# Spreading the value matmuls of an attention phase over its slots, and moving two DMA issues ahead

## The chip, the cores and the metric

One NeuronCore of a Trainium2 chip runs the whole program. The metric is the device time of one execution in microseconds: 2837.36 us as the median of three runs (2836.67 to 2837.53). All durations below are from one execution that the hardware profiler recorded.

## The reference

x has 16 rows (batch) of 512 positions and 512 features. Two layers follow one another, everything in float32.

```python
# layer 0: softmax attention, 16 heads of 32, per batch row
xn = layer_norm(x);  q, k, v = xn @ Wq + bq, xn @ Wk + bk, (xn @ Wv + bv) * mask
att = softmax over positions m of (q . k + mask bias)      # 512 x 512 for each head
y = att @ v
h = silu(layer_norm(y) * (1 + scale) + shift) @ Wout + bout;  x = x + h
# layer 1: linear attention, 8 heads of 64: softmax of q over features, of k over
# positions, y = q @ (k^T v), then the same modulation, silu, projection and residual
```

## The kernel before

The program has two phases. The attention phase makes q, k, v and the weighted values y of layer 0 for all 16 batch rows and stores y to DRAM. The projection phase does everything else. The change touches the attention phase alone.

**Steps.** A batch row b has 16 heads in four groups of four, g = 0 to 3. One pass (b) is four steps (b, g), and the middle passes are a loop. A step holds 16 scores tiles of 128 x 512, that is four heads times four tiles mt of 128 key positions. Every scores tile is computed twice: once with queries on the partitions, for the row maximum (`max_scores`, L506, then VectorE's `maximum`, L879), and once with keys on the partitions and the maximum subtracted inside the matmul, for the exponential (`exp_scores`, L521, then ScalarE's exp, L745, into `probs`).

**Slots.** A step has 16 slots k. In slot k TensorE does exponential tile e = k - 3 of its own step (so e = 13, 14, 15 fall into slots 0, 1, 2 of the next step), the maximum tiles of the *next* step in slots 0 to 10 (one or two in each), and quarters of the projections for two steps ahead: q in slots 0 to 3, k in slots 4 to 7 (every step), v in slots 8 to 11 and 13 to 15 (g = 0 and 3), transposes of the next row's x in slots 8, 9, 11, 13 (g = 1). In g = 2, slots 8 to 15 hold no projection. A projection quarter is three matmuls of 128 x 512. So slots 0 to 7 are dense on TensorE, and the others are thinner.

**Blocks.** `weigh_values(b, g, mt)` (L532) multiplies the four heads' probabilities of tile mt with v. It is four heads side by side on 32 columns of the array each, accumulated over mt into `y_bank`. `sum_probs` (L546) does the same with a column of ones on `probs_sum`, which GpSimd adds up over mt (L284). ScalarE's `copy_y` moves `y_bank` to `y_stage` after tile mt = 3, and SyncE's `store_y` sends it to DRAM. Tile mt = 0 of the next step waits for that copy. Each group of such matmuls between two ordinary ones is called a block below.

**Waits.** Two PSUM banks alternate for the maxima and two for the exponentials: `max_scores(m)` waits until VectorE has read tile m - 2, `exp_scores(k)` until ScalarE has finished tile k - 2. `transpose_max` (L512, slot 12) waits for all 16 maxima. The first `max_scores` of a step waits for `stack_in`: seven DMAs that put q and k of that group (high and low parts, mask rows) into `q_stack` and `k_stack`. ScalarE issues the high parts (L726, two DMAs of 256 KB for q and two for k), SyncE the low parts (`stack_low`, L327, one of 256 KB each). The first `exp_scores` of a step waits for `shift_in`: the maxima, sent as two rows by SyncE (`shift_rows`, L333). `load_x` (L393) is 1024 KB and is not needed before the next pass. Each engine runs its instructions strictly in the written order, SyncE too.

Of the kernel before, what the change touches and what calls it, by code (L numbers as in the profile page):

```python
# [30 lines left out]
TT = T // P  # L31
# [3 lines left out]
NG = KT  # L35
# [69 lines left out]
def attention_phase(nc, shared, x, mask, mask1, norm_w, norm_b, q_w, q_b, k_w, k_b, v_w, v_b, cond, films, b_vectors,  # L105
# [3 lines left out]
    B = x.shape[0]  # L109
    with ExitStack() as ctx:  # L110
# [97 lines left out]
        def uses_of(g, last):  # L208
            u = []
            if not last or g < NG - 2:  # L210
                u += ["q", "k"]
            if g == 0:
                u += ["v2"]
            if g == 1 and not last:
                u += [f"x{tt}" for tt in range(TT - 1)]
            if g == NG - 1 and not last:
                u += ["v0"]
            if not last or g < NG - 1:
                u += ["m"]
            if g == 1 and not last:  # L220
                u += [f"x{TT - 1}"]
            if g == 0:
                u += ["v3"]
            if g == NG - 1 and not last:
                u += ["v1"]
            return u
# [21 lines left out]
        def use(b, g, what, last=False):  # L248

            n = len(FIRST_USES) + sum(len(uses_of(h, last)) for h in range(g)) + uses_of(g, last).index(what)  # L250
            return n, b * USES + n

        def step_of(b, g):
            return b * NG + g
# [36 lines left out]
        def _(sp):  # L291
# [30 lines left out]
            def mask_rows(b, g):  # L322
                sp.dma_start(k_stack[96:98, g, :, :].bitcast(F32),
                             mb_dram[b].unsqueeze(1).broadcast_to([2, HG, T])).then_inc(stack_in[g], DMA)

            def stack_low(n, g):
                sp.dma_start(stack_rows(n, LOW_ROW[n], g), stage[n][:, 1, :].bitcast(F32)).then_inc(stack_in[g], DMA)  # L327

            def shift_rows(b, g, count):

                sp.wait_ge(work_read, count)
                for part in range(2):
                    sp.dma_start(q_stack[ROWS_MAX + part:ROWS_MAX + part + 1, g, :, :].bitcast(F32),  # L333
                                 shift[:, part, :].bitcast(F32)).then_inc(shift_in[g], DMA)
# [31 lines left out]
            def step(b, g, last=False, first=False):  # L366
                if not last or g < NG - 2:
                    s_b, s_g = (b, g + 2) if g + 2 < NG else (b + 1, g + 2 - NG)
                    if not (first and g + 2 < NG):

                        sp.wait_ge(exp_full, SLOTS * (step_of(b, g) - 1))
                    mask_rows(s_b, s_g)
                if not last or g < NG - 2:
                    sp.wait_ge(work_read, use(b, g, "q", last)[1] + 1)
                    stack_low("q", s_g)

                if not last or g < NG - 2:
                    sp.wait_ge(work_read, use(b, g, "k", last)[1] + 1)
                    stack_low("k", s_g)
                if not (first and g == 0):  # L380
                    store_y(b, g - 1) if g else store_y(b - 1, NG - 1)
                if g == 0 and not first:
                    store_sums(b - 1)
                if not last or g < NG - 1:
                    n_b, n_g = (b, g + 1) if g + 1 < NG else (b + 1, 0)
                    shift_rows(n_b, n_g, use(b, g, "m", last)[1] + 1)
                if g == 2 and not last and not (type(b) is int and b + 2 >= B):

                    sp.wait_ge(work_full, use(b, 1, f"x{TT - 1}")[1] + 1)
                    load_x(b + 2)  # L390

            def load_x(b):
                sp.dma_start(x_sb[:, :, :], x[b].rearrange("(t p) d -> p t d", p=P)).then_inc(x_in, DMA)  # L393

            def store_y(b, g):
                sp.wait_ge(y_read, step_of(b, g) + 1)

                sp.dma_start(yT_dram[b].rearrange("(j g l) t -> g j l t", j=HG, g=NG)[g], y_stage[:, g % 2, :]).then_inc(y_stored[g % 2], DMA)

            def store_sums(b):  # L400
                sp.wait_ge(sums_read, b + 1)
                for j in range(HG):
                    sp.dma_start(sums_dram[b][NG * j:NG * j + NG, :], sums_stage[DH0 * j:DH0 * j + NG, :]
                                 ).then_inc(sums_stored, DMA)
# [4 lines left out]
            for g in range(NG):  # L409
                step(0, g, first=True)  # L410
# [52 lines left out]
        def _(pe):  # L463
# [50 lines left out]
            def exp_scores(b, g, k, first=False):  # L514

                mt, j = k // HG, k % HG
                if k == 0:
                    pe.wait_ge(shift_in[g], 2 * DMA * (b + 1))
                if not (first and k < 2):
                    pe.wait_ge(exp_done, SLOTS * step_of(b, g) + k - 1)  # L520
                pe.matmul(exp_bank[k % 2][:, :], k_stack[0:ROWS_EXP, g, j, mt * P:(mt + 1) * P],  # L521
                          q_stack[0:ROWS_EXP, g, j, :], start=True, stop=True).then_inc(exp_full, 1)

            def weigh_values(b, g, mt):

                s = step_of(b, g)
                pe.wait_ge(exp_done, SLOTS * s + HG * (mt + 1))
                pe.wait_ge(v_done, TT * b + mt + 1)
                if mt == 0 and not (type(s) is int and s == 0):
                    pe.wait_ge(y_read, s)  # L530
                for j in range(HG):
                    last = pe.matmul(y_bank[DH0 * j:DH0 * (j + 1), :],  # L532
                                     v_sb[:, mt, P * j + DH0 * g:P * j + DH0 * (g + 1)],
                                     probs[:, mt, j, :], start=(mt == 0), stop=(mt == TT - 1))
                last.then_inc(pv_done, 1)

            def sum_probs(b, g):

                s = step_of(b, g)
                pe.wait_ge(probs_added, (TT - 1) * (s + 1))  # L540
                if type(s) is int and s == 0:
                    pe.wait_ge(film_step, 2)
                if g == 0 and not (type(b) is int and b == 0):
                    pe.wait_ge(sums_read, b)
                for j in range(HG):
                    last = pe.matmul(sums_bank[DH0 * j:DH0 * (j + 1), :], head_sel[:, g, :],  # L546
                                     probs_sum[:, j, :], start=(g == 0), stop=(g == NG - 1))
                last.then_inc(sums_full, 1)
# [33 lines left out]
            for i, m in enumerate((mask_full, mb1_full)):  # L582
                for tt in range(TT):
                    last = pe.transpose(max_bank[1][:, (i * TT + tt) * B:(i * TT + tt + 1) * B], m[:, tt * P:(tt + 1) * P],
                                        ident[0:B, 0:B])
            last.then_inc(cols_made, 1)
            pe.wait_ge(cond_act, 1)
            for ct in range(CT):
                last = pe.transpose(y_bank[:, ct * B:(ct + 1) * B], cond_rows[:, ct * P:(ct + 1) * P], ident[0:B, 0:B])
# [12 lines left out]
            for i, what in enumerate("qk"):  # L602
# [7 lines left out]
                for g in range(NG):  # L610
                    last = pe.transpose(exp_bank[i][:, g * P:(g + 1) * P], full_bias[:, i, g * P:(g + 1) * P], ident[:, :])
# [29 lines left out]
            def exp_slot(b, g, e, first=False):  # L641

                exp_scores(b, g, e, first)
                before = (b, g - 1) if g else (b - 1, NG - 1)
                if e == 5 and not first:
                    weigh_values(*before, 2)
                    weigh_values(*before, 3)
                    sum_probs(*before)
                if e == 8:
                    weigh_values(b, g, 0)  # L650
                    weigh_values(b, g, 1)

            def step(b, g, last=False, first=False):
                banks = {}
# [46 lines left out]
                step(B - 1, g, last=True)  # L701
            for e in range(SLOTS - LAG, SLOTS):
                exp_slot(B - 1, NG - 1, e)
            weigh_values(B - 1, NG - 1, 2)
            weigh_values(B - 1, NG - 1, 3)
            sum_probs(B - 1, NG - 1)


# [1 line left out]
        def _(act):  # L710
# [26 lines left out]
            def exp(b, g, k, first=False):  # L737
                mt, j = k // HG, k % HG
                s = step_of(b, g)
                act.wait_ge(exp_full, SLOTS * s + k + 1)  # L740
                if j == 0 and not first:

                    act.wait_ge(pv_done, TT * (s - 1) + mt + 1)
                    act.wait_ge(probs_added, (TT - 1) * (s - 1) + max(mt, 1))
                act.activation(probs[:, mt, j, :], exp_bank[k % 2][:, :], ACT.Exp).then_inc(exp_done, 1)  # L745
# [46 lines left out]

            def exp_slot(b, g, e, first=False):
                exp(b, g, e, first)
                if e == 5 and not first:
                    copy_y(*((b, g - 1) if g else (b - 1, NG - 1)))
                if e == 8 and g == 0 and not first:
                    copy_sums(b - 1)
# [1003 lines left out]
```

## Time and profile before

| | |
|---|---|
| profiled execution / its span | 2837.53 us / 2835.7 us |
| median of three runs | 2837.36 us |
| attention phase, projection phase | about 0 to 1590 us, 1590 to 2836 us |
| busy in the span: TensorE, VectorE, GpSimd, ScalarE | 2684.1 (95%), 1822.6 (64%), 1343.5 (47%), 1228.2 us (43%) |
| max_scores, exp_scores (L506, L521) on TensorE | 426.6 us, 422.5 us, 1024 each |
| weigh_values (L532), sum_probs (L546) | 2048 and 512 instructions, 247.7 and 66.7 us |
| exp on ScalarE (L745), maximum on VectorE (L879) | 596 ns and 687 ns each |
| GpSimd's sum (L284) | 4.6 us each, three per step |

Matmuls are pipelined: 128 x 512 ones start 0.235 us apart though each is shown 0.40 us long. So the distance from start to start says what a matmul costs, and an idle time shown as 0.3 us is a loss of more than that.

### The profile page before, as it was taken

Reading aid. Unit: us, or ns where it says so; the run is one execution under the profiler, and the core shown is the slowest. Engines: PE = TensorE matmul, PEld = TensorE weight load, DVE = VectorE, ACT = ScalarE, POOL = GpSimd, SP = SyncE. Lnnn points to the kernel's source line nnn. Section 1 sums busy time; section 2 is a strip of 40 time slices with the busy share of each in tenths; the row PEclk is TensorE's granted clock in tenths of the full one; section 3 lists DMA queues with packets and bytes.
Section 4 is the critical chain, followed back from the end, with each engine's and each line's share of the span. In section 5 each row is a group of like instructions: output and inputs, shape, how many; then the busy total and the mean of one; then the engine's idle time right before and its main releaser. Section 6 shows DMA issues by size and latency. Waiting matters only on the chain. (4 is left out here: it accounts for less than half of the span.)

```text
span 2835.7 us, 43874 instructions
## 1 busy us (share of the span) xinstructions
PE 2684.1 (95%) x13890; PEld 1951.8 (69%) x13890; DVE 1822.6 (64%) x3276; ACT 1228.2 (43%) x2040; POOL 1343.5 (47%) x598
## 2 busy tenths in 40 slices
PE   6899999999999999999999689999999999999997
PEld 3565566556655665566555468888888888888886
DVE  4666666666666666666665566777676677666673
ACT  2455555555555555555555423333333333333332
POOL 0365655655666565556566323433333333433332
PEclk9999999999999999999999799999999999999999
DMA  7555656665666566656654411111111111111100
GB/s 181 123 95 95 94 80 94 94 96 78 94 97 98 74 97 98 96 78 96 95 83 69 147 35 49 49 49 45 48 49 45 36 46 41 49 49 35 47 30 30
DMA packets 114915, 211.44 MB, mean 75 GB/s; under 512 B 12408, under 2 KB 14508, under 8 KB 114876
## 3 DMA queue, kind: packets, MB, share of 16 engines
q1 hardware_dynamic: 78012, 143.81, 21.7%
q10 hardware_dynamic: 36864, 67.13, 17.8%
q8 instruction: 22, 0.36, 0.1%
q14 instruction: 17, 0.14, 0.0%
HBM read 74.87 MB, written 34.18 MB: 38 GB/s over the span
## 5 line engine op out<-in xcount | busy, mean ns | idle before, releaser
L879 DVE TENSOR_REDUCE negmax<-max_bank 128x1 f32<-128x512 f32 x1024 | 684.5, 687 | 333.6 <-PE max_bank L506 329.4
L745 ACT ACTIVATE probs<-exp_bank 128x512 f32<-128x512 f32 x1024 | 591.9, 596 | 564.2 <-PE exp_bank L521 469.0
L284 POOL TENSOR_TENSOR probs_sum<-probs_sum,probs 128x2048 f32<-128x2048 f32 x126 | 580.6, 4608 | 86.2 <-ACT probs L745 83.8
L284 POOL TENSOR_TENSOR probs_sum<-probs 128x2048 f32<-128x2048 f32 x63 | 287.9, 4570 | 587.0 <-ACT probs L745 587.0
L506 PE MATMUL max_bank<-k_stack,q_stack 98*128 98x512 f32 x1024 | 426.6, 418 | 27.6 <-DVE negmax L879 22.8
L521 PE MATMUL exp_bank<-q_stack,k_stack 100*128 100x512 f32 x1024 | 422.5, 424 | 23.1 <-ACT probs L745 22.5
L506 PEld LDWEIGHTS max_bank<-k_stack,q_stack 98*128 98x128 f32 x1024 | 195.2, 191 | 149.0 <-issue 58.5
L521 PEld LDWEIGHTS exp_bank<-q_stack,k_stack 100*128 100x128 f32 x1024 | 193.6, 190 | 127.6 <-ACT probs L745 73.1
L1500 POOL TENSOR_TENSOR sT_lo<-silu,sT_hi 128x512 fp32r<-128x512 f32 x128 | 172.8, 1370 | 175.8 <-DVE sT_hi L1615 175.8
L532 PE MATMUL y_bank<-probs,v_sb 128*32 128x512 f32 x2048 | 247.7, 602 | 0.0
L1281 PE MATMUL b_work<-ident,area 128*128 128x128 f32 x1536 | 192.8, 281 | 23.8 <-DMA b_sums<-sums_scratch 12.0
L1255 PE MATMUL b_work<-b_wout_hi,sT_hi 128*128 128x512 f32 x512 | 201.7, 394 | 9.6 <-issue 5.1
L1281 PEld LDWEIGHTS b_work<-ident,area 128*128 128x128 f32 x1536 | 175.9, 145 | 37.9 <-DVE area L1584 13.0
L1255 PE MATMUL b_work<-b_wout_lo,sT_hi 128*128 128x512 f32 x512 | 201.1, 393 | 0.0
L1255 PE MATMUL b_work<-b_wout_hi,sT_lo 128*128 128x512 f32 x512 | 200.9, 392 | 0.0
L1495 POOL TENSOR_TENSOR rstd_y<-var_eps_y,b_minus_half 128x4 f32<-128x4 f32 x32 | 32.7, 1022 | 333.6 <-DVE var_eps_y L1579 333.6
L1615 DVE CAST sT_hi<-silu 128x512 fp32r<-128x512 f32 x128 | 102.2, 820 | 103.5 <-ACT silu L1440 103.5
L1479 ACT ACTIVATE area<-area 128x512 f32<-128x512 f32 x64 | 40.4, 632 | 275.0 <-POOL area L1545 275.0
L1440 ACT ACTIVATE silu<-b_work,film_b,film_a 128x512 f32<-128x512 f32 x128 | 93.0, 775 | 128.7 <-PE b_work L1281 101.5
L874 DVE TENSOR_TENSOR v_sb<-work_bank,v_bias 128x512 f32<-128x512 f32 x64 | 44.2, 691 | 153.8 <-PE work_bank L489 153.8
L1515 POOL TENSOR_TENSOR result<-area,row_out 128x512 f32<-128x512 f32 x64 | 83.1, 1308 | 125.2 <-DMA out_x<-result 125.2
L532 PEld LDWEIGHTS y_bank<-probs,v_sb 128*32 128x32 f32 x2048 | 53.7, 109 | 123.6 <-issue 121.1
(203 smaller groups left out, 5308.6 us busy)
## 6 DMA issues: line engine op xcount, KB each, us to landing
q_stack<-q_stage ACTq DMA_DIRECT2D x128, 256.0 KB
k_stack<-k_stage ACTq DMA_DIRECT2D x128, 256.0 KB
x_sb<-in_x SPq DMA_DIRECT2D x16, 1024.0 KB, 5.4
q_stack<-q_stage SPq DMA_DIRECT2D x64, 256.0 KB
k_stack<-k_stage SPq DMA_DIRECT2D x64, 256.0 KB
yT_scratch<-y_stage SPq DMA_DIRECT2D x64, 256.0 KB
area<-yT_scratch SPq DMA_DIRECT2D x16, 1024.0 KB, 5.3
area<-in_x SPq DMA_DIRECT2D x64, 256.0 KB, 2.8
```

What stands on the lines that cost most here:

```text
L284: eng.tensor_tensor(probs_sum[:, :, :], so_far, probs[:, mt, :, :], ALU.add).then_inc(probs_added, 1)
L506: pe.matmul(max_bank[m % 2][:, :], q_stack[0:ROWS_MAX, g, j, nt * P:(nt + 1) * P], k_stack[0:ROWS_MAX, g, j, :], start=True, stop=True).th ...
L521: pe.matmul(exp_bank[k % 2][:, :], k_stack[0:ROWS_EXP, g, j, mt * P:(mt + 1) * P], q_stack[0:ROWS_EXP, g, j, :], start=True, stop=True).th ...
L532: last = pe.matmul(y_bank[DH0 * j:DH0 * (j + 1), :], v_sb[:, mt, P * j + DH0 * g:P * j + DH0 * (g + 1)], probs[:, mt, j, :], start=(mt == ...
L745: act.activation(probs[:, mt, j, :], exp_bank[k % 2][:, :], ACT.Exp).then_inc(exp_done, 1)
L879: dve.tensor_reduce(negmax[:, m:m + 1], max_bank[m % 2][:, :], AXX, ALU.max, negate=True).then_inc(max_done, 1)
L1255: last = pe.matmul(out, lhs(a, kt), rhs(c, kt), start=(kt == 0 and a + c == 0), stop=(kt == KT - 1 and a == 1))
L1281: last = pe.transpose(out[:, i * P:(i + 1) * P], src(i), ident[:, :])
L1440: act.activation(silu[:, kt % SILUS, :], bank(u), ACT.Silu, scale=film_columns(film_a[film], kt, row), bias=film_columns(film_b[film], kt, ...
L1500: pool.tensor_tensor(sT_lo[:, kt, :], silu[:, kt % SILUS, :], sT_hi[:, kt, :].bitcast(F32), ALU.subtract).then_inc(sT_lo_done, 1)
L1515: pool.tensor_tensor(result[:, tt, :], x_sb[:, tt, :], rows["out1"][:, :], ALU.add).then_inc(result_biased, 1)
L1615: dve.tensor_copy(sT_hi[:, kt, :], silu[:, kt % SILUS, :]).then_inc(sT_hi_done, 1)
```

## The change

In the order of TensorE, the blocks of a step move. Before: after exponential tile 5 one block with mt = 2 and mt = 3 and the sums of the previous step, and after tile 8 one block with mt = 0 and mt = 1 of the step itself. Now: mt = 3 of the previous step after tile 2, mt = 0, 1, 2 of the step after tiles 6, 10, 14, and the previous step's sums after tile 7, each on its own. ScalarE's `copy_y` moves from after tile 5 to after tile 2. On SyncE the store of y goes ahead of the low part of k, and in g = 2 the load of x goes ahead of the shift rows.

```diff
@@ sync engine, step @@
                     stack_low("q", s_g)
+                if not (first and g == 0):
+                    store_y(b, g - 1) if g else store_y(b - 1, NG - 1)
                 if not last or g < NG - 2:
                     sp.wait_ge(work_read, use(b, g, "k", last)[1] + 1)
                     stack_low("k", s_g)
-                if not (first and g == 0):
-                    store_y(b, g - 1) if g else store_y(b - 1, NG - 1)
                 if g == 0 and not first:
                     store_sums(b - 1)
+                if g == 2 and not last and not (type(b) is int and b + 2 >= B):
+                    sp.wait_ge(work_full, use(b, 1, f"x{TT - 1}")[1] + 1)
+                    load_x(b + 2)
                 if not last or g < NG - 1:
                     n_b, n_g = (b, g + 1) if g + 1 < NG else (b + 1, 0)
                     shift_rows(n_b, n_g, use(b, g, "m", last)[1] + 1)
-                if g == 2 and not last and not (type(b) is int and b + 2 >= B):
-                    sp.wait_ge(work_full, use(b, 1, f"x{TT - 1}")[1] + 1)
-                    load_x(b + 2)
@@ tensor engine, exp_slot @@
                 exp_scores(b, g, e, first)
                 before = (b, g - 1) if g else (b - 1, NG - 1)
-                if e == 5 and not first:
-                    weigh_values(*before, 2)
-                    weigh_values(*before, 3)
+                if e in (6, 10, 14):
+                    weigh_values(b, g, (e - 6) // 4)
+                if e == 2 and not first:
+                    weigh_values(*before, TT - 1)
+                if e == 7 and not first:
                     sum_probs(*before)
-                if e == 8:
-                    weigh_values(b, g, 0)
-                    weigh_values(b, g, 1)
@@ tensor engine, after the last step @@
-            weigh_values(B - 1, NG - 1, 2)
-            weigh_values(B - 1, NG - 1, 3)
+            weigh_values(B - 1, NG - 1, TT - 1)
             sum_probs(B - 1, NG - 1)
@@ scalar engine, exp_slot @@
                 exp(b, g, e, first)
-                if e == 5 and not first:
+                if e == 2 and not first:
                     copy_y(*((b, g - 1) if g else (b - 1, NG - 1)))
```

TensorE in a step with g = 2, from behind exponential tile 5 to tile 13. The four heads of one mt are "x4". Before:

```order
L532 MATMUL y_bank<-probs,v_sb 32x512 x8
L546 MATMUL sums_bank<-probs_sum,head_sel 32x512 x4
L506 MATMUL max_bank<-k_stack,q_stack 128x512
L521 MATMUL exp_bank<-q_stack,k_stack 128x512
L506 MATMUL max_bank<-k_stack,q_stack 128x512 x2
L521 MATMUL exp_bank<-q_stack,k_stack 128x512
L506 MATMUL max_bank<-k_stack,q_stack 128x512
L521 MATMUL exp_bank<-q_stack,k_stack 128x512
L532 MATMUL y_bank<-probs,v_sb 32x512 x8
L521 MATMUL exp_bank<-q_stack,k_stack 128x512
L512 MATMUL work_bank<-ident,negmax 16x128
L521 MATMUL exp_bank<-q_stack,k_stack 128x512 x4
```

The same place now, from exponential tile 6 on (its first row):

```order
L521 MATMUL exp_bank<-q_stack,k_stack 128x512
L532 MATMUL y_bank<-probs,v_sb 32x512 x4
L506 MATMUL max_bank<-k_stack,q_stack 128x512 x2
L521 MATMUL exp_bank<-q_stack,k_stack 128x512
L546 MATMUL sums_bank<-probs_sum,head_sel 32x512 x4
L506 MATMUL max_bank<-k_stack,q_stack 128x512
L521 MATMUL exp_bank<-q_stack,k_stack 128x512 x2
L512 MATMUL work_bank<-ident,negmax 16x128
L521 MATMUL exp_bank<-q_stack,k_stack 128x512
L532 MATMUL y_bank<-probs,v_sb 32x512 x4
L521 MATMUL exp_bank<-q_stack,k_stack 128x512 x3
L506 MATMUL max_bank<-k_stack,q_stack 128x512
```

The block of twelve (L532 x8 with L546 x4) and the block of eight are gone, and three blocks of four stand here. The blocks with mt = 2 and mt = 3 now lie in slots 1 and 5 of the next step, among projections.

SyncE in the same step (`mask_bias_scratch` is the mask row DMA of the step's start), before:

```order
L327 DMA q_stack<-q_stage 32x4x512
L327 DMA k_stack<-k_stage 32x4x512
L398 DMA yT_scratch<-y_stage 4x32x512
L333 DMA q_stack<-shift 1x16x128 x2
L393 DMA x_sb<-in_x 128x4x512
L323 DMA k_stack<-mask_bias_scratch 2x4x512
```

and now:

```order
L327 DMA q_stack<-q_stage 32x4x512
L398 DMA yT_scratch<-y_stage 4x32x512
L327 DMA k_stack<-k_stage 32x4x512
L393 DMA x_sb<-in_x 128x4x512
L333 DMA q_stack<-shift 1x16x128 x2
L323 DMA k_stack<-mask_bias_scratch 2x4x512
```

The y store moved ahead of the low part of k (L327 on `k_stack`), and the load of x ahead of the two shift rows (L333).

## Rows read from the trace of the kernel before

**Rows 1.** Stretches of the span: length, busy time per engine (instructions), TensorE's granted clock, DMA share, GB/s.
```profile
80.00:1590.00 1510.00, 1431.39 (x7190) 894.23 (x7188) 938.73 (x1590) 788.91 (x1355) 885.75 (x219) 0.99 0.58 88
792.40:795.80 3.40, 1.86 (x12) 0.99 (x10) 1.70 (x4) 2.75 (x6) 2.31 (x1) 1.00 0.18 66
795.80:799.20 3.40, 3.40 (x9) 2.63 (x10) 1.09 (x3) 1.59 (x3) 3.33 (x1) 0.53 0.03 7
```

**Rows 2.** Waits of TensorE, 100 to 1590 us: total us, times, longest.
```profile
PE exp_bank L521 <- ACT probs L745: 22.5, 56, 0.7
PE max_bank L506 <- DVE negmax L879: 17.4, 36, 3.2
PE work_bank L496 <- DVE xT_lo L860: 12.6, 15, 0.9
```

**Rows 3.** TensorE in order of time, a step with g = 2: start, us, what.
```profile
804.90 0.39 PE L506 MATMUL max_bank<-k_stack,q_stack 98*128 98x512 f32 x1
805.21 0.52 PE L521 MATMUL exp_bank<-q_stack,k_stack 100*128 100x512 f32 x1
...
807.90 0.40 PE L521 MATMUL exp_bank<-q_stack,k_stack 100*128 100x512 f32 x1
808.23 1.92 PE L532 MATMUL y_bank<-probs,v_sb 128*32 128x512 f32 x16
809.97 1.04 PE L546 MATMUL sums_bank<-probs_sum,head_sel 128*32 128x512 f32 x8
810.95 0.50 PE L506 MATMUL max_bank<-k_stack,q_stack 98*128 98x512 f32 x1
811.29 0.39 PE L521 MATMUL exp_bank<-q_stack,k_stack 100*128 100x512 f32 x1
811.52 0.39 PE L506 MATMUL max_bank<-k_stack,q_stack 98*128 98x512 f32 x1
812.23 0.50 PE L506 MATMUL max_bank<-k_stack,q_stack 98*128 98x512 f32 x1 [0.32 <-DVE negmax L879]
...
817.20 0.98 PE L521 MATMUL exp_bank<-q_stack,k_stack 100*128 100x512 f32 x2 [0.34 <-ACT probs L745]
818.39 0.50 PE L521 MATMUL exp_bank<-q_stack,k_stack 100*128 100x512 f32 x1 [0.20 <-ACT probs L745]
```

**Rows 4.** TensorE in order of time, the next step, g = 3.
```profile
829.00 0.39 PE L521 MATMUL exp_bank<-q_stack,k_stack 100*128 100x512 f32 x1
...
843.00 0.40 PE L521 MATMUL exp_bank<-q_stack,k_stack 100*128 100x512 f32 x1
```

**Rows 5.** TensorE in order of time, the step before, g = 1.
```profile
783.32 0.39 PE L521 MATMUL exp_bank<-q_stack,k_stack 100*128 100x512 f32 x1
...
795.76 0.59 PE L521 MATMUL exp_bank<-q_stack,k_stack 100*128 100x512 f32 x1 [0.70 <-ACT probs L745]
```

**Rows 6.** ScalarE in order of time, same step as rows 3.
```profile
808.59 1.21 ACTq L726 DMA_DIRECT2D k_stack<-k_stage  x2
809.91 0.60 ACT L745 ACTIVATE probs<-exp_bank 128x512 f32<-128x512 f32 x1 [1.35 <-issue]
```

**Rows 7.** SyncE's DMA issues in that step.
```profile
812.86 0.61 SPq L327 DMA_DIRECT2D k_stack<-k_stage  x1
...
817.28 1.23 SPq L333 DMA_DIRECT2D q_stack<-shift  x2
818.78 0.41 SPq L393 DMA_DIRECT2D x_sb<-in_x  x1
```

**Rows 8.** DMA queues, 809.9 to 814.1 us: packets, MB, share of 16 engines.
```profile
q10 hardware_dynamic: 273, 0.51, 103.8%
q1 hardware_dynamic: 9, 0.00, 0.3%
```

**Rows 9.** DMA queues, 814.1 to 816.4 us.
```profile
q1 hardware_dynamic: 151, 0.28, 96.5%
```

**Rows 10.** DMA queues, 819.6 to 823.4 us.
```profile
q1 hardware_dynamic: 536, 1.06, 75.1%
```


## The prediction

> **What bounds the kernel now.** I read the stretches first. In the attention phase TensorE is busy for 1431 of 1510 us, VectorE for 939, ScalarE 789, GpSimd 886, DMA 0.58 of its time, at a mean granted clock of 0.99 [rows 1]. So TensorE's own stream sets the length, wherever it does not wait. The projection phase is not changed and only slides. Then the waits of TensorE: ScalarE's exponentials 22.5 us, VectorE's maxima 17.4, the low parts of x 12.6 [rows 2]. Last the order of time of one step of each kind, since a wait costs more than its idle time. Ordinary matmuls start 0.235 us apart (811.29 to 811.52), and after a block or a wait the second one starts 0.34 after the first (810.95 to 811.29) [rows 3].
>
> I cut each step from the start of exponential tile 5 to that of tile 13 (slot 8 to slot 0 of the next step). This segment is 12.44 us for g = 1, 10.49 for g = 2, 14.00 for g = 3 [rows 3 to 5], and g = 0 is like g = 3, as both hold 24 matmuls of v. The rest of a step is the dense part.
>
> **What a block costs.** Start to start, weighing and sums take 1.74 us for four rounds of four heads' half passes (808.23 to 809.97), 0.435 a round. One mt is two rounds, and so are the sums. The block after tile 5 has six rounds, 2.61 us, and from tile 5 to the second matmul behind it 3.39 us pass (807.90 to 811.29) [rows 3]. Without it there would be 0.47. So 2.92 us, and 0.31 are for going in and out. A lone mt or sum has not been seen in this trace. Its price lies between 0.87 (nothing for in and out) and 1.3 us (the same overhead and half as much again). I take 0.87 + 0.31 = 1.18, since the nearest row is a block with the same neighbours. Before there are two blocks in a step, now five. That is 3 x 0.31 = 0.93 us more per step, 59 us over 63 steps. It is paid unless it falls where TensorE waits anyway.
>
> **Segments now.** Each loses four rounds (mt = 2 and 3), 1.74 us, and gains one overhead, 0.31, as three blocks stand there instead of two. So 1.43 us go, and the waits change.
>
> g = 3 and g = 0: the new block after tile 10 (slot 13) stands right ahead of the second v tile and covers the wait for VectorE's v that comes there now (about 0.6 us with its re-entry). 14.00 - 1.43 - 0.6 = 12.0.
>
> g = 2, from tile 5 at zero. Two chains bound it: a maximum tile follows two earlier at 1.28 us or more (810.95 to 812.23) and an exponential tile two earlier at 1.19 or more (817.20 to 818.39) [rows 3]. Maximum 12 at 0.24, tile 6 at 0.47, block, maximum 13 at 1.78, 14 at 2.12. Tile 7 would come at 2.36 but needs tile 5's exponential, which starts 2.01 after tile 5 because ScalarE first issues the two k DMAs (808.59 for 1.21 us, exponential at 809.91) [rows 6]. It takes 0.60, so tile 7 is at 2.66. The long block used to cover this. Sums, maximum 15 at 4.0, tile 8 at 4.3, 9 at 4.6. The transpose of the maxima needs maximum 15 read, at 5.3, a wait of about 0.5 that the old second block covered. Tile 10 at 5.5, block, 11 at 6.8, 12 at 7.15. Tile 13 needs tile 11, 6.8 + 1.19 = 8.0. So 10.49 becomes 8.0. VectorE's low part of k and the maxima behind it were what TensorE waited for at 812.23. They now come earlier, with less in front.
>
> g = 1: 12.44 - 1.43 = 11.0, and the waits. The wait of the fourth x transpose is covered by the block after tile 10. New are one at maximum 12 (VectorE is behind there with the normalisation), one at the maxima's transpose, and one of about 1 us at tile 13, behind ScalarE's high part of x. I come to 10.4, from 9.8 (VectorE has caught up) to 11.0 (waits as now).
>
> Together the segments shorten by 2.0 + 2.5 + 2.0 + 2.0 = 8.5 us in a pass of four steps.
>
> **The dense part now.** Two blocks per step stand in slots 1 and 5, where TensorE is full. 2 x 1.18 = 2.36. One small wait goes: tile 3 starts 0.31 after its neighbour (804.90 to 805.21) [rows 3], behind ScalarE's q DMAs, and its re-entry is another 0.1, together 0.18. The block in slot 5 covers it. 2.18 x 4 = 8.7 us per pass. So the moves on TensorE alone end at +0.2 us per pass: what the thin slots give up, the dense ones take.
>
> **The DMAs.** The engines are full while q and k parts move: ScalarE's queue has 103.8% of 16 engines from 809.9 to 814.1, and SyncE's has 0.3%, though it issued k's low part at 812.86. Then that part runs alone with 96.5% until 816.4 [rows 7 to 9]. So k's low part lands some 8.5 us after tile 5 however early it is issued. The next step's first maximum tile needs it. Before, that was at 10.8 in g = 2, 2.3 us later. Now it would be at 8.3. Also the y store now comes ahead of k's low part in the queue. I put its part of the engines at 0.4 us (0 if it fits between q and k, 1.0 if it delays k by as much as a 256 KB part shares). So the tile waits to about 8.9, 0.6 us, in g = 2 alone, since the others reach that tile at 10.7 or later. In g = 2 the load of x, 1.06 MB at 75.1% of the engines from 819.6 to 823.4 [rows 10], now runs ahead of the shift rows in the same queue: from 8.9 to some 12.7, rows there at 13.5. Tile 0 needs them. It comes 15 matmuls and one block (4.7 us) after the first maximum tile, at 13.7. I count nothing, with 0 to 1.5 us as bounds. Issues were at 812.86, 817.28 and 818.78 [rows 7]. The earlier copy and store of y are late for nobody: mt = 0 comes four tiles after the copy.
>
> **The clock.** TensorE runs at 1.2 GHz from 795.8 to 799.2 (0.53), after a stretch of g = 1 in which it was busy 1.86 of 3.40 us [rows 1]. By the mean of 0.99 over 1510 us these falls cost about 15 us. Now g = 1 has a block in that stretch, but g = 2 ends in waits of about 0.6 and 0.6 us. I leave the falls as they are, with -15 us as the other bound.
>
> **The sum.** Per pass +0.2 + 0.6 = +0.8 us, over 15 passes +12. From the profiled execution's 2837.5 (the median is 0.2 less) this gives 2849.
>
> **A rule against the change.** ScalarE's and SyncE's queues were served one after the other in the rows (103.8% and 0.3%) [rows 8]. If they shared instead, the 1 MB would press on k's high part. The Trainium skill, page DMA: Bandwidth & Descriptors, section Queues, rings and completion order, has each engine go round-robin between its queues, packet by packet. By that rule the load of x would also share with the end of k's high part. With k's parts 6.5 us long and x issued 3.0 us after tile 5 it could hold k back by some 0.4 us more, 6 us in all, 2855. This trace does not agree with it. Since 2855 lies within the forecast's own range, it gets 0.05 of the forecast's chance below.
>
> **Rivals.**
> Heavy DMA: the load of x holds the shift rows beyond tile 0 by 1 to 1.5 us in 14 passes, on top of the sum, 2863 to 2870. For it: one queue, 1 MB in front. Against: 0.2 us of slack by my count and ring order for k. 0.15.
> Balance with a better clock: the sum stands but the falls go, 2849 - 13 = 2836. For it: g = 1's two long idle times are split. Against: g = 2 is now as thin. 0.22, which is also where a change that does nothing in sum would end.
> Faster: in the thin slots VectorE and ScalarE catch up behind the short blocks, so that of my new waits (0.3, 0.5, 0.6 in g = 2; 0.4, 0.6, 1.0 in g = 1) half go, 1.5 us per pass or more, as tile 13 no longer ends either segment. It decides from 0.8 us per pass on. 2849 - 22 = 2827, and 2814 with a better clock. Against it: the 1.19 us chain of two banks is a floor. 0.27.
> The forecast, slower by waits that stay and blocks that are paid, has 0.36, with 2843 to 2863 as its own range.
>
> **Chances.** This kernel's runs can tell 0.2% (5.7 us) from no change. Faster 0.27, within 0.2% 0.22, slower 0.36 + 0.15 = 0.51. Range 2820 to 2869: it leaves out the better clock with all waits gone, and the heavy end.
>
> **What would show it.** TensorE's weighing should start at five places a step, 1.18 us each with neighbours. Segments should measure 12.0, 10.4, 8.0, 12.0. In g = 2 the first maximum tile waits for the DMA on k_stack. In the chain of waits ScalarE's share rises, and that of v and of x's low part goes. If lone blocks cost 0.9, the time is 30 us or more lower, and if the clock's row in the stretches shows 1.00, it is 13 lower. I would be wrong altogether if waits that I took for fixed (tiles 7 and 13) are gone.

## The result, and the profile after

The changed kernel takes 2916.06 us in the median of four runs (2910.99 to 2922.12), the kernel before 2837.45 beside it. The ratio is 1.027, interval 1.026 to 1.029. It is slower, as forecast, but by 79 us and not by 12, and outside the range that was given. The profiled execution took 2913.82 us, its span is 2912.0.

The stretches of the changed kernel: the attention phase, the stretch ahead of the first maximum tile that follows g = 2 in one pass, and the one behind it (length, busy time of TensorE, its loads, VectorE, ScalarE, GpSimd, then the granted clock, DMA share, GB/s).

```profile
80.00:1665.00 1585.00, 1498.55 (x7189) 883.63 (x7188) 940.13 (x1590) 779.50 (x1355) 884.52 (x219) 0.97 0.53 84
849.00:852.40 3.40, 1.09 (x3) 0.34 (x3) 0.00 (x0) 1.68 (x3) 3.32 (x2) 0.93 1.05 142
853.40:860.30 6.90, 6.90 (x23) 3.74 (x23) 2.30 (x4) 1.19 (x2) 1.95 (x1) 0.61 0.11 38
```

The phase ends some 75 us later. TensorE's granted clock over it is 0.97 where it was 0.99 [rows 1]. TensorE is busy for 1.09 of 3.40 us, and after it the clock is 0.61 over 6.9 us, where before it was 0.53 over 3.4 us.

The waits of TensorE in the phase (total us, times, longest):

```profile
PE max_bank L506 <- DMA k_stack<-k_stage: 37.3, 16, 2.7
PE exp_bank L521 <- ACT probs L743: 23.1, 50, 0.7
PE work_bank L512 <- DVE xT_lo L858: 8.2, 15, 0.6
PE work_bank L512 <- DVE negmax L877: 5.6, 17, 0.4
PE max_bank L506 <- DVE negmax L877: 3.1, 5, 2.1
```

Against [rows 2], VectorE's maxima hold TensorE for 3.1 us at L506 where it was 17.4, and v's and the low part of x's waits are gone from their places or shorter (8.2 for 12.6, now at the transpose of the maxima). What is new is the first row: 37.3 us, in every pass once, for the DMA that brings k's parts. The same step with g = 2 as in [rows 3], TensorE in order of time, from tile 5 on:

```profile
841.70 0.40 PE L521 MATMUL exp_bank<-q_stack,k_stack 100*128 100x512 f32 x1
...
842.50 1.06 PE L532 MATMUL y_bank<-probs,v_sb 128*32 128x512 f32 x8
...
844.43 0.51 PE L521 MATMUL exp_bank<-q_stack,k_stack 100*128 100x512 f32 x1 [0.20 <-ACT probs L743]
844.87 1.06 PE L546 MATMUL sums_bank<-probs_sum,head_sel 128*32 128x512 f32 x8
...
847.15 0.28 PE L512 MATMUL work_bank<-ident,negmax 128*16 128x128 f32 x1 [0.32 <-DVE negmax L877]
...
850.05 0.49 PE L521 MATMUL exp_bank<-q_stack,k_stack 100*128 100x512 f32 x1 [0.45 <-ACT probs L743]
852.94 0.79 PE L506 MATMUL max_bank<-k_stack,q_stack 98*128 98x512 f32 x1 [2.40 <-DMA k_stack<-k_stage]
853.53 0.63 PE L489 MATMUL work_bank<-xT_hi,wq_hi 128*128 128x512 f32 x1
853.95 0.63 PE L489 MATMUL work_bank<-xT_lo,wq_hi 128*128 128x512 f32 x1
```

Tile 5 is at 841.70 and tile 13 at 850.05. The first maximum tile could start right behind it and starts at 852.94, 11.2 us after tile 5. After it the projection's matmuls start 0.42 us apart (853.53, 853.95) and not 0.235: the clock is at 1.2 GHz.

SyncE's issues in that step (start, us, what), to be held against [rows 7]:

```profile
839.10 0.63 SPq L398 DMA_DIRECT2D yT_scratch<-y_stage  x1
843.87 0.61 SPq L327 DMA_DIRECT2D k_stack<-k_stage  x1
844.75 0.41 SPq L393 DMA_DIRECT2D x_sb<-in_x  x1
848.09 1.20 SPq L333 DMA_DIRECT2D q_stack<-shift  x2
```

And the DMA queues from 843.4 to 849.3 us (packets, MB, share of 16 engines):

```profile
q10 hardware_dynamic: 288, 0.52, 59.1%
q1 hardware_dynamic: 254, 0.49, 47.3%
```

ScalarE's queue, with k's high parts, has 59.1% of the engines in this stretch, and 47.3% went to SyncE's, where [rows 8] had 103.8% and 0.3%. Shorter stretches tell more. From 844 to 845 us, and from 847 to 849.2 us:

```profile
q10 hardware_dynamic: 73, 0.12, 85.3%
q1 hardware_dynamic: 50, 0.10, 26.2%
...
q1 hardware_dynamic: 119, 0.22, 83.9%
q10 hardware_dynamic: 33, 0.06, 22.7%
```

In the first, SyncE's queue holds about a quarter of the engines. That is the y store, since k's low part was issued only at 843.87. ScalarE's queue has the others. In the second it is the other way round: a quarter is still busy with k's high parts, and k's low part has begun on the rest. So the store keeps four engines from k's high parts first, and these then keep the same share from k's low part.

### The profile page after: what moved, and what is told of

Its sections match the earlier page's. It is cut to its first block and busy times, and to the rows that moved or that the text cites. A ratio compares the mean times of both kernels' runs of the same rounds, so it can differ in the third digit from the quotient of the medians.

```text
span 2912.0 us, 43874 instructions
## 1 busy us (share of the span) xinstructions
PE 2748.6 (94%) x13890; PEld 1938.7 (67%) x13890; DVE 1823.8 (63%) x3276; ACT 1218.8 (42%) x2040; POOL 1342.1 (46%) x598
## 5 line engine op out<-in xcount | busy, mean ns | idle before, releaser
L506 PE MATMUL max_bank<-k_stack,q_stack 98*128 98x512 f32 x1024 | 446.8, 440 | 50.8 <-DMA k_stack<-k_stage 40.8
L521 PE MATMUL exp_bank<-q_stack,k_stack 100*128 100x512 f32 x1024 | 416.2, 418 | 23.7 <-ACT probs L743 23.1
L506 PEld LDWEIGHTS max_bank<-k_stack,q_stack 98*128 98x128 f32 x1024 | 195.7, 193 | 324.9 <-issue 183.3
L532 PE MATMUL y_bank<-probs,v_sb 128*32 128x512 f32 x2048 | 286.7, 633 | 0.7 <-ACT probs L743 0.7
L1464 ACT ACTIVATE area<-area,kmax 128x512 f32<-128x512 f32 x64 | 46.1, 720 | 196.4 <-DVE kmax L1639 196.2
L1568 DVE BATCH_NORM_STATS2 b_stats<-area 128x6 f32<-128x512 f32 x192 | 126.7, 680 | 0.0
## 6 DMA issues: line engine op xcount, KB each, us to landing
x_sb<-in_x SPq DMA_DIRECT2D x16, 1024.0 KB, 10.4
```

Of the source, the lines that this page charges most:

```text
L506: pe.matmul(max_bank[m % 2][:, :], q_stack[0:ROWS_MAX, g, j, nt * P:(nt + 1) * P], k_stack[0:ROWS_MAX, g, j, :], start=True, stop=True).th ...
L532: last = pe.matmul(y_bank[DH0 * j:DH0 * (j + 1), :], v_sb[:, mt, P * j + DH0 * g:P * j + DH0 * (g + 1)], probs[:, mt, j, :], start=(mt == ...
L1568: last = dve.bn_stats(stats[:, tt, :], src[:, tt, :])
```

## The experiments

Each kernel was compared with the kernel before on the same chip. The ratio is that of the medians, with its 95% interval.

**Both moves on SyncE taken back.** The blocks stay spread.

```diff
 # against the changed kernel: y store behind k's low part, load of x behind the shift rows
-                store_y(...)
                 if ...: sp.wait_ge(work_read, use(b, g, "k", last)[1] + 1); stack_low("k", s_g)
+                store_y(...)
-                if g == 2 ...: load_x(b + 2)
                 shift_rows(...)
+                if g == 2 ...: load_x(b + 2)
```

> The changed kernel with both moves on SyncE taken back: the y store is again issued behind k's low part, the load of x behind the shift rows. The blocks of matmuls and the copy of y stay moved. In the changed kernel TensorE waited 37 us (16 times, up to 2.7) for the DMA on k_stack in g = 2, and its clock fell for 6.8 us in every pass. Theory Y (the y store ahead of k's parts in the queue holds k back) and theory X (the 1 MB load of x shares the engines with k's parts) both expect that wait to go to 0.6 us a pass or less, under 10 us in all. If the longer clock falls come from that wait (theory C), they go back to what they were before the change or vanish, and the time is 2830 to 2850 us. If the falls come from the spread blocks themselves (theory B), they stay, and the time is about 2875.

Measured: 2841.22 us, ratio 1.001 (1.000 to 1.002). Its stretch of the phase, and its waits:

```profile
100.00:1540.00 1440.00, 1399.38 (x6904) 838.37 (x6902) 910.25 (x1550) 745.13 (x1297) 858.63 (x213) 1.00 0.56 90
```

```profile
PE exp_bank L521 <- ACT probs L743: 23.0, 50, 0.7
...
PE max_bank L506 <- DMA k_stack<-k_stage: 3.7, 15, 0.4
```

So 75 of the 79 us come from SyncE's order. The wait for k's parts is 3.7 us in all, 0.25 in each of 15 passes, and the clock is 1.00: there are no falls between 100 and 1540 us at all, where the kernel before has 0.99. Theory C holds here, theory B (the blocks make the clock fall) is out.

**Only the load of x put back, and only the y store put back.**

```diff
 # x_undone, against the changed kernel
-                if g == 2 ...: load_x(b + 2)
                 shift_rows(...)
+                if g == 2 ...: load_x(b + 2)
 # y_undone, against the changed kernel
-                store_y(...)
                 if ...: sp.wait_ge(work_read, use(b, g, "k", last)[1] + 1); stack_low("k", s_g)
+                store_y(...)
```

> The changed kernel with the load of x put back behind the shift rows, and the y store left ahead of k's low part. Theory Y: the wait on k_stack stays at about 2.4 us a pass, the time at 2900 to 2916. Theory X: the wait goes, and the time falls to 2830 to 2850 as with both taken back.

> The changed kernel with the y store put back behind k's low part, and the load of x left ahead of the shift rows. Theory Y: the wait on k_stack goes, and the time is 2830 to 2855 (the y store, now behind the load of x or next to it, matters to nobody). Theory X: the wait stays at about 2.4 us a pass, and the time at 2900 or more.

Measured: with the load of x put back, 2916.39 us, 1.028 (1.026 to 1.030). With the y store put back, 2844.11 us, 1.002 (1.001 to 1.003). The waits of the first and of the second:

```profile
PE max_bank L506 <- DMA k_stack<-k_stage: 37.1, 15, 3.2
```

```profile
PE max_bank L506 <- DMA k_stack<-k_stage: 4.0, 15, 0.5
...
PE exp_bank L521 <- DMA q_stack<-shift: 1.1, 2, 0.8
```

The y store alone does it. The load of x, on which I had built the slowest rival, makes tile 0 wait for the shift rows twice, 1.1 us in all. Theory X is out.

**Only the two moves on SyncE**, on the kernel before.

```diff
 # against the kernel before
+                store_y(...)
                 if ...: sp.wait_ge(work_read, use(b, g, "k", last)[1] + 1); stack_low("k", s_g)
-                store_y(...)
+                if g == 2 ...: load_x(b + 2)
                 shift_rows(...)
-                if g == 2 ...: load_x(b + 2)
```

> The kernel before with only the two moves on SyncE. Its first maximum tile of the next step comes 10.8 us after tile 5 in g = 2, in the changed kernel it would have come at 8.7. If k's parts land at about 11 us after tile 5, as in the changed kernel, both theories expect a wait of 0.2 to 1 us a pass and 2840 to 2855 us. If the time is the same as before within 0.2%, then the moves on SyncE cost nothing unless the segment is short. Above 2860 would mean that they cost something by themselves.

Measured: 2884.16 us, 1.017 (1.015 to 1.018). This is above both theories' range. By what was written down, above 2860 means that the moves cost something by themselves, without a shorter segment.

```profile
PE max_bank L506 <- DMA k_stack<-k_stage: 14.0, 12, 1.5
```

```profile
100.00:1540.00 1440.00, 1360.12 (x6709) 854.25 (x6708) 884.91 (x1512) 734.03 (x1263) 835.26 (x209) 0.97 0.55 88
```

The wait was 14.0 us and thus of the size expected. But the time rose by 46, and the clock went from 0.99 to 0.97, which was in no expectation. Two points of clock over 1440 us are about 29 us, and with the wait of 14 that is 43 of the 46.

**The y store cut into four.** Why does a store of 256 KB hold k's parts back by more than 2 us? In the kernel before it ran alone for a while (stretch 816.4 to 818.5, same columns as above):

```profile
816.40:818.50 2.10, 1.56 (x6) 0.63 (x4) 0.56 (x2) 1.81 (x4) 1.83 (x2) 1.00 0.25 87
```

The DMA share is 0.25 at 87 GB/s: four of 16 engines' worth. The Trainium skill, page DMA: Bandwidth & Descriptors, section Why a DMA increments its semaphore by 16 and not by 1, says that a transfer runs on the largest number of engines up to 16 that divides the slowest dimension of both sides. The store's target is 4 x 32 x 512, so four. The trace agrees, with 0.25. The stores of k's parts are 32 x 4 x 512, and they fill the engines [rows 8, 9].

```diff
 # store_y of the changed kernel, one DMA of 4 x 32 x 512; the waits on y_stored count four times as many
-                sp.dma_start(yT_dram[b].rearrange("(j g l) t -> g j l t", j=HG, g=NG)[g], y_stage[:, g % 2, :])
+                for j in range(HG):
+                    sp.dma_start(yT_dram[b].rearrange("(j g l) t -> g j l t", j=HG, g=NG)[g][j],
+                                 y_stage[DH0 * j:DH0 * (j + 1), g % 2, :])
```

> The changed kernel, with each y store cut into four DMAs of 32 rows (one per head) in the same place of SyncE's order, ahead of k's low part. While the y store of the kernel before ran alone, the DMA engines were busy for 0.26 of 16 engines' time: theory N (narrow) says that it runs on four engines only, keeps those busy for 2.7 us and makes k's parts late on just those, while the same 256 KB over all 16 engines would cost 0.7 us. It expects the wait on k_stack to fall from 37 us to 15 or less, and the time to 2840 to 2865 us. Theory Q (a place in the queue ahead of k's low part costs by the bytes or by the DMAs issued, whatever their shape) expects the wait to stay at 30 us or more and the time at 2900 or more.

Measured: 2841.88 us, 1.001 (1.000 to 1.002).

```profile
PE max_bank L508 <- DMA k_stack<-k_stage: 6.4, 15, 0.6
```

```profile
854.58 1.93 SPq L399 DMA_DIRECT2D yT_scratch<-y_stage  x4
859.33 0.61 SPq L327 DMA_DIRECT2D k_stack<-k_stage  x1
```

The same bytes in the same place of the order, 1.93 us of issuing for 0.63, and the wait falls from 37.3 to 6.4 us, the time by 74. Theory N holds. It is the width of the store. k's parts use all 16 engines [rows 8, 9], and four of these had the y store in front.

The same cut on the kernel with only SyncE's moves:

> The kernel before with only the two moves on SyncE (2884 us, 14 us of waits for k_stack, up to 1.5) and each y store cut into four DMAs of 32 rows. If the cost of the moves is the narrow y store ahead of k's low part, the wait goes to under 3 us, the clock has as few falls as before, and the time is within 0.3% of the kernel before, 2831 to 2847. If the load of x ahead of the shift rows has its own cost with these blocks, it stays above 2850.

Measured: 2834.61 us, 0.9985 (0.9976 to 0.9995), with no wait on k_stack left among the longer ones. All 46 us of that kernel were the narrow store's.

**The y store behind k's low part in g = 2 alone.**

```diff
 # against the changed kernel
-                if not (first and g == 0):
+                if g != 2 and not (first and g == 0):
                     store_y(b, g - 1) if g else store_y(b - 1, NG - 1)
                 if ...: sp.wait_ge(work_read, use(b, g, "k", last)[1] + 1); stack_low("k", s_g)
+                if g == 2:
+                    store_y(b, g - 1)
```

> The changed kernel with the y store put back behind k's low part in the steps with g = 2 alone, ahead of it in the others. If the late k part is paid only where the step's segment is short (g = 2), as the waits of the trace say, this gives what putting it back everywhere gave, 2840 to 2850 us, with under 6 us of wait on k_stack. If y stores of the other steps cost something too, it lies between that and 2916, at 2870 or so.

Measured: 2851.23 us, 1.005 (1.003 to 1.006), with 5.7 us of wait for k_stack. The wait is as expected, and the time is 1 us above the expected range. Nearly all of the loss sits in g = 2. The 7 us above the kernel with the store put back everywhere (the intervals of the two just touch) are not explained. One of its 15 waits was of 2.0 us.

**A pause without a DMA.** Does the clock fall because TensorE waited, or because the DMA engines were crowded? The kernel is the one with both moves taken back (2841 us), with this added.

```diff
 # scalar engine, behind exponential tile 13 of g = 2
+                    if g == NG - 1 and k == 0 and not last:
+                        for i in range(4):
+                            if not (type(b) is int and b == 0 and i == 0):
+                                act.wait_ge(pause, 4 * b + i)
+                            act.activation(junk[:, :], v_bias[:, 0:D // 2], ACT.Copy).then_inc(pause, 1)
 # tensor engine, ahead of the first maximum tile
+                        if g == NG - 1 and k == 0:
+                            pe.wait_ge(pause, 4 * b + 4)
```

> The changed kernel with both moves on SyncE taken back (2841 us, no wait for k_stack above 0.5 us, granted clock 1.00 in the phase), plus a pause that has nothing to do with DMA: in every pass, ahead of the first maximum tile after g = 2, TensorE waits until ScalarE has done four extra copies of 128 x 256 into an unused tile, one after the other. That is about 2 us of idle TensorE, 30 us over 15 passes. Theory C (the clock falls after such a wait, whatever ends it) expects half-speed stretches of 3.4 to 6.8 us in most passes as in the changed kernel, and 2890 to 2920 us. Theory D (the falls come with the crowded DMA engines) expects no falls and 2871 us, up to 2880.

Measured: 2909.47 us, 1.025 (1.023 to 1.027).

```profile
PE max_bank L508 <- ACT junk L810: 37.9, 15, 2.5
PE exp_bank L523 <- ACT probs L747: 20.2, 37, 0.7
```

```profile
100.00:1540.00 1440.00, 1368.57 (x6577) 813.48 (x6577) 871.66 (x1488) 733.99 (x1297) 820.12 (x205) 0.97 0.54 86
```

The wait is 37.9 us, and the time rose by 68. The clock is 0.97, as in the changed kernel. Theory C holds: at least 30 us of the loss come from the clock that falls with the wait, and no wait for a DMA is needed for it. The pause also took the place of other waits, of nearly all of the 3.7 us for k_stack and of 2.8 of the 23.0 for exponentials. With these counted, the clock's share is about 36 us.

**The second block split**, on the kernel before, with SyncE's order of before. This was to see whether the good half of the change can be had alone.

```diff
                 if e == 8:
                     weigh_values(b, g, 0)
+                if e == 10:
                     weigh_values(b, g, 1)
```

> The kernel before with one edit: its second block (mt = 0 and 1 after tile 8) is split, mt = 0 stays after tile 8, mt = 1 goes after tile 10. SyncE's order is that of before. One more block in a step costs 0.31 us, 20 us over 64 steps. It stands where TensorE waits now: for v in g = 0 and 3 (0.57 each with re-entry), for the low part of x in g = 1 (1.1), for exponentials in g = 2 (0.6). So 2.8 us less waiting and 1.2 more overhead in a pass, -1.6 us, -25 us over 15.5 passes. Theory C (the clock falls after stretches of waiting in g = 1) adds -14 us, since the stretch is filled: 2797 to 2812. If the falls stay, 2810 to 2822. If blocks cost more than they cover, 2840 or more.

Measured: 2805.15 us, 0.989 (0.987 to 0.991).

```profile
PE exp_bank L521 <- ACT probs L746: 21.0, 39, 0.8
PE max_bank L506 <- DVE negmax L880: 17.5, 36, 3.2
```

```profile
100.00:1540.00 1440.00, 1392.13 (x7027) 860.35 (x7025) 920.77 (x1570) 774.84 (x1331) 886.63 (x219) 1.00 0.60 91
```

Two waits of before are gone, the one for x's low part (12.6 us in [rows 2]) and the one for v:

```profile
PE work_bank L489 <- DVE v_sb L874: 9.8, 31, 0.3
```

And the clock is 1.00. This is inside the range that theory C gave.

**And the sums of g = 2 later.**

```diff
                 if e == 5 and not first:
                     weigh_values(*before, 2)
                     weigh_values(*before, 3)
+                if e == (7 if g == 2 else 5) and not first:
                     sum_probs(*before)
```

> As the kernel with the second block split, and in g = 2 the sums alone move from after tile 5 to after tile 7, where the fourth-last maxima wait for VectorE now (0.69 us with re-entry) for 0.31 us more overhead. So 0.2 to 0.4 us less in a pass, 3 to 6 us in all, against the kernel with the split alone. If the maxima wait elsewhere instead, it is the same or 5 us more.

Measured: 2797.76 us, 0.986 (0.984 to 0.987), 7.4 us less than with the split alone, somewhat more than the 3 to 6 us expected.

```profile
PE max_bank L506 <- DVE negmax L881: 9.5, 21, 3.2
```

The maxima's wait went from 17.5 to 9.5 us. This kernel is 1.4% faster than the one before, and the fastest of all.

## Why the prediction was wrong

**What a block costs: right.** I took 1.18 us for a lone block. In the changed kernel (g = 1, start and us) it is:

```profile
822.37 0.39 PE L521 MATMUL exp_bank<-q_stack,k_stack 100*128 100x512 f32 x1
822.69 1.07 PE L546 MATMUL sums_bank<-probs_sum,head_sel 128*32 128x512 f32 x8
823.68 0.50 PE L506 MATMUL max_bank<-k_stack,q_stack 98*128 98x512 f32 x1
824.03 0.40 PE L521 MATMUL exp_bank<-q_stack,k_stack 100*128 100x512 f32 x1
```

From tile 7 at 822.37 to the second matmul behind the block at 824.03 it is 1.66, less 0.47 for two ordinary ones, 1.19.

**The segments: right within 0.4 us.** Forecast 8.0 for g = 2 and measured 8.35 (841.70 to 850.05). The waits stand where I put them: tile 7 for ScalarE (844.43), the maxima's transpose (847.15), tile 13 (850.05, idle 0.45). In g = 1 it was 10.4 forecast, and 818.78 to 828.92 is 10.1. In g = 3 and g = 0 it was 12.0 forecast, and 12.1 measured (868.10 to 880.23, 892.90 to 905.02). The dense part is right too: from tile 13 to the next step's tile 5 it takes 12.78 us (828.92 to 841.70), where before it took 10.61 (818.39 to 829.00) [rows 3, 4], 2.17 more for a forecast of 2.18.

With SyncE's moves taken back, the kernel is 2.6 us slower than before. That this is near the forecast's +3 us for the moves on TensorE (0.2 in each of 15 passes) is in part luck: the 2.6 hold a gain from the clock that the +3 did not have. By the forecast's own 15 us for the falls, the moves cost some 17 us without it.

**When k's parts land: the step that failed.** I wrote that the y store's part of the engines is 0.4 us, at most 1.0, and that the first maximum tile after g = 2 waits to 8.9 us after tile 5. It waited to 11.2. I priced the store by its bytes, as if it were spread over all 16 engines. It runs on four, and is about 3 us long there (256 KB at 87 GB/s). The row that could have told me was in the trace of before: a DMA share of 0.25 while the store ran alone. The cut into four, at the same place, took the cost away, so the width is shown to be the cause. It also matters that the shorter segment of g = 2, which I had right, removed the slack that had hidden late k parts. With the longer segment the same moves cost 14 us of waits and not 37.

**One queue after the other: read from a row that could not show it.** I read 103.8% and 0.3% [rows 8] as the engines serving ScalarE's queue first. In the kernel before the low part was issued at 812.86, 1.2 us before the high parts were through at 814.1. Even the 8 KB of shift rows take 1.9 us from issue to landing, so it had probably no packets to send before the high parts were done, and there was nothing to share. That part is argued from the rows and was not tested. In the changed kernel both queues had work. From 844 to 845 us the y store moved 0.10 MB in 1 us, no less than the 87 GB/s that it has alone, though k's high parts were in the other queue. From 847 to 849.2 us k's high parts kept a quarter of the engines, though k's low part was in the other queue. So the 59.1% and 47.3% are no proof of two queues taking turns on one engine. They look like engines that each finish what came first, in whichever queue it stands. The rows do not name the engines, so this is inferred from the shares. By the Trainium skill, page DMA: Bandwidth & Descriptors, section Queues, rings and completion order, each engine goes round-robin between its queues, packet by packet. These rows do not agree with it over the length of a store of 3 us.

**The load of x: right.** I counted nothing for it. Measured 1.1 us of waits in all (y store put back). The rival built on it (heavy DMA) had 1 to 1.5 us in each of 14 passes, and did not happen.

**The clock: the second failure, and of the same size.** I left the falls as they were, with -15 us as the only other bound. I had no case in which they grow. They fell away when the blocks were spread (1.00, both moves taken back), as my rival had it, and came back larger when the wait stood in g = 2: 0.03 of 1585 us, some 48 us at most, part of it inside the wait itself. The sum of the changed kernel then reads: +2.6 for the matmuls, clock's gain included, +34 for the wait (37.3 less the 3.7 that stay with the moves taken back), and the rest of the 75, about 41, for the clock. The clock's part is a difference, but the pause gave nearly the same, 36, for a wait of the same length.

## What to carry to other kernels

Price a DMA by how many engines its shape gives it, and read that from the DMA share of a stretch in which it runs alone. The narrow store here made the wide transfers behind it some 2.7 us late (11.2 for 8.5 us after tile 5), about its own length. When a step is shortened, look first at which transfer ends in the slack that goes. A new wait of TensorE behind a thin stretch can cost more than its idle time, since the clock falls with it: here 37.9 us of it cost 68, and 14.0 us cost 46. In these runs splitting a block of matmuls paid where each piece replaced a wait: one split gave 1.1%. The changed kernel's spread, with SyncE's order of before, gave nothing, as two of its five blocks stand where TensorE is full and cost 2.2 us a step there.

## What was unexpected of the hardware

A wait of about 2.5 us once in a pass of about 99 us, whether it ended in a DMA (37.3 us in all) or in a ScalarE copy (37.9), came with a granted clock of 0.97 over the phase. The kernel with small waits alone has 1.00. So 37.9 us of idle time cost 68 us of run time. And a 256 KB store on four engines moved at 87 GB/s, while 1.06 MB of x used 75.1% of the engines [rows 10].
